# Last group of a two-layer block: squares chunk by chunk in four PSUM banks, tail by halves

### What is the reference?

```python
def reference(L0_attn_x, L0_attn_W, L0_attn_b, L0_ffn_w_up, L0_ffn_w_down):   # x: 8 groups of 512 tokens, 128 features
    x = L0_attn_x
    x = x + _L0_attn_ref(_layernorm(x, axis=-1), L0_attn_W, L0_attn_b)
    x = x + _L0_ffn_ref(_layernorm(x, axis=-1), L0_ffn_w_up, L0_ffn_w_down)
    return x

# _L0_attn_ref: q, k, v = split(x W^T + b); softmax(q k^T / 128, axis=1) v

def _ternary_linear(x, w):
    alpha = jnp.mean(jnp.abs(w))
    w_t = jnp.sign(w) * (jnp.abs(w) > 0.5 * alpha).astype(w.dtype)
    w_q = w + jax.lax.stop_gradient(w_t - w)
    d = x.shape[-1]
    rms = jnp.sqrt(jnp.sum(x * x, axis=-1, keepdims=True)) / jnp.sqrt(jnp.asarray(d, x.dtype))
    x_norm = x / (rms + EPS)
    return jnp.einsum('bsd,fd->bsf', x_norm, w_q)

# _L0_ffn_ref (128 -> 512 -> 128 features):
h = jax.nn.gelu(_ternary_linear(x, w_up), approximate=False)
return _ternary_linear(h, w_down)
```

### What does the change do?

For the last group alone, the passes for the squares are made chunk by chunk (`last_sum_squares`), each tile in a bank of its own (`psT`, `psS0`, `psS1`, `psQ`). The passes of chunk 0 for tiles 0 and 1 stand ahead of the down projection of the group before; the others stand behind it. The down projection of the last group writes tiles 0 and 1 to `psO`, and tiles 2 and 3 to the bank `psS2`, and signals each half. The roots (GpSimd, two columns at a time), the denominators (now VectorE), the reciprocals, the additions and the stores of the last group go by halves of its tokens. On VectorE two remainders of the last group now stand ahead of the diagonals of the group before, and two behind; the additions of that group are made two and two, around the diagonals of the last group.

```diff
--- before.py
+++ after.py
@@ -133,6 +133,10 @@
         rms = sb("rms", [P, TILES])
         rmsd = sb("rmsd", [P, TILES])
         rrms = sb("rrms", [P, TILES])
+        last_meansq = sb("last_meansq", [P, TILES])
+        last_rms = sb("last_rms", [P, TILES])
+        last_den = sb("last_den", [P, TILES])
+        last_rrms = sb("last_rrms", [P, TILES])

@@ -215,6 +219,12 @@
         rrms_ready = sem("rrms_ready")
         down_done = sem("down_done")
         x3_ready = sem("x3_ready")
+        last_q_done = sem("last_q_done")
+        last_meansq_ready = sem("last_meansq_ready")
+        last_rms_ready = sem("last_rms_ready")
+        last_den_ready = sem("last_den_ready")
+        last_rrms_ready = sem("last_rrms_ready")
+        last_x3_ready = sem("last_x3_ready")
         stored = sem("stored")
 
         EXP_SCALE, OUT_SCALE, M_SCALE, V_SCALE, T_UP, T_DN, NT_UP, NT_DN = range(8)
@@ -249,6 +259,10 @@
 
         def key_bank(n):
             return psO[:, :, :].rearrange("p t d -> p (t d)") if n < 2 else psT[:, :]
+
+
+        last_gram = [psT, psS[0], psS[1], psQ]
+        last_down = [psO, psS[2][:, :].rearrange("p (t d) -> p t d", t=TILES)]
 
         block = ctx.enter_context(nc.Block())
 
@@ -261,10 +275,14 @@
             sp.dma_start(ffn_w[:, 1, :], wdn_d).then_inc(dn_loaded, 16)
             for g in range(2, GROUPS):
                 sp.dma_start(x[:, g, :], x_v[g]).then_inc(x_loaded[g], 16)
-            for g in range(GROUPS):
+            for g in range(GROUPS - 1):
                 sp.wait_ge(x3_ready, g + 1)
                 sp.dma_start(out_v[g], x[:, g, :]).then_inc(stored, 16)
-            sp.wait_ge(stored, 16 * GROUPS)
+            sp.wait_ge(last_x3_ready, 1)
+            sp.dma_start(out_v[GROUPS - 1][:, 0:2 * D], x[:, GROUPS - 1, 0:2 * D]).then_inc(stored, 16)
+            sp.wait_ge(last_x3_ready, 2)
+            sp.dma_start(out_v[GROUPS - 1][:, 2 * D:], x[:, GROUPS - 1, 2 * D:]).then_inc(stored, 16)
+            sp.wait_ge(stored, 16 * (GROUPS + 1))
 
         @block.scalar
         def _(act):
@@ -462,7 +480,10 @@
                 root_meansq(s - 1)
                 if s + 3 < B_END:
                     roots(s + 3)
-            root_meansq(B_END - 1)
+            for half in range(2):
+                pool.wait_ge(last_meansq_ready, half + 1)
+                nc.gpsimd.tensor_tensor(last_rms[:, 2 * half:2 * half + 2], last_meansq[:, 2 * half:2 * half + 2],
+                                        p_half[:, 0, 0:2], ALU.pow).then_inc(last_rms_ready, 1)
 
         @block.vector
         def _(dve):
@@ -590,16 +611,41 @@
                 dve.wait_ge(rms_ready, g + 1)
                 nc.vector.reciprocal(rrms[:, :], rmsd[:, :]).then_inc(rrms_ready, 1)
 
-            def add_ffn(s):
+            def add_ffn(s, tiles=range(TILES)):
                 g = s - A_END
                 dve.wait_ge(rrms_ready, g + 1)
                 dve.wait_ge(down_done, g + 1)
                 out = down_bank(s)
-                for t in range(TILES):
+                for t in tiles:
                     last = nc.vector.scalar_tensor_tensor(
                         out=x[:, g, t * D:(t + 1) * D], in0=out[:, t, :], scalar=rrms[:, t:t + 1],
                         in1=x[:, g, t * D:(t + 1) * D], op0=ALU.mult, op1=ALU.add)
-                last.then_inc(x3_ready, 1)
+                if TILES - 1 in tiles:
+                    last.then_inc(x3_ready, 1)
+
+            def last_mean_square(half):
+                dve.wait_ge(last_q_done, half + 1)
+                for t in (2 * half, 2 * half + 1):
+                    last = nc.vector.scalar_tensor_tensor(
+                        out=on_diag[:, t, :], in0=last_gram[t][:, 0:P], scalar=S_H**-2 / F,
+                        in1=ident[:, :], op0=ALU.mult, op1=ALU.mult, accum_out=last_meansq[:, t:t + 1])
+                last.then_inc(last_meansq_ready, 1)
+
+            def add_last(half):
+                cols = slice(2 * half, 2 * half + 2)
+                dve.wait_ge(last_rms_ready, half + 1)
+                nc.vector.tensor_scalar(last_den[:, cols], last_rms[:, cols], RMS_EPS, S_H, ALU.add,
+                                        ALU.mult).then_inc(last_den_ready, 1)
+                dve.wait_ge(last_den_ready, half + 1)
+                nc.vector.reciprocal(last_rrms[:, cols], last_den[:, cols]).then_inc(last_rrms_ready, 1)
+                dve.wait_ge(last_rrms_ready, half + 1)
+                dve.wait_ge(down_done, GROUPS + half)
+                for t in (2 * half, 2 * half + 1):
+                    last = nc.vector.scalar_tensor_tensor(
+                        out=x[:, GROUPS - 1, t * D:(t + 1) * D], in0=last_down[half][:, t, :],
+                        scalar=last_rrms[:, t:t + 1],
+                        in1=x[:, GROUPS - 1, t * D:(t + 1) * D], op0=ALU.mult, op1=ALU.add)
+                last.then_inc(last_x3_ready, 1)
 
             nc.vector.memset(part[:, :], 0.0)
             nc.vector.memset(ones[:, :], 1.0)
@@ -706,8 +752,8 @@
             h_rest(A_END, 2)
             h_rest(A_END, 3)
             token_stats(A_END + 4)
-            for s in range(A_END + 1, B_END):
-                if s > A_END + 1 and s + 1 < B_END:
+            for s in range(A_END + 1, B_END - 1):
+                if s > A_END + 1:
                     x_rest(s + 1)
                 if s + 2 < B_END:
                     norm_reciprocal(s + 2)
@@ -726,9 +772,18 @@
                     add_attention(A_END - 1)
                 rms_reciprocal(s - 1)
                 add_ffn(s - 1)
-            mean_square(B_END - 1)
-            rms_reciprocal(B_END - 1)
-            add_ffn(B_END - 1)
+            h_rest(B_END - 1, 0)
+            h_rest(B_END - 1, 1)
+            mean_square(B_END - 2)
+            h_rest(B_END - 1, 2)
+            h_rest(B_END - 1, 3)
+            rms_reciprocal(B_END - 2)
+            add_ffn(B_END - 2, range(0, 2))
+            last_mean_square(0)
+            last_mean_square(1)
+            add_ffn(B_END - 2, range(2, TILES))
+            add_last(0)
+            add_last(1)
 
         @block.tensor
         def _(pe):
@@ -855,7 +910,26 @@
                         nc.tensor.matmul(out[:, t, :], hi, tern[:, 1, c * P:(c + 1) * P], start=(c == 0), stop=False)
                         last = nc.tensor.matmul(out[:, t, :], lo, tern_half[:, c * P:(c + 1) * P],
                                                 start=False, stop=(c == FC - 1))
+                    if s == B_END - 1 and t == 1:
+                        out = last_down[1]
+                        last.then_inc(down_done, 1)
                 last.then_inc(down_done, 1)
+
+            def last_sum_squares(c, tiles):
+
+                pe.wait_ge(hlo_ready, FC * (GROUPS - 1) + c + 1)
+                for t in tiles:
+                    if c == 0 and t == 3:
+                        pe.wait_ge(meansq_ready, GROUPS - 1)
+                    if c == 0 and t == 2:
+                        pe.wait_ge(hlo_ready, FC * (GROUPS - 1) + 2)
+                    out = last_gram[t][:, 0:P]
+                    hi = h_hi[:, (B_END - 1) % 2, c, t * P:(t + 1) * P]
+                    lo = h_lo[:, (B_END - 1) % 2, c, t * P:(t + 1) * P]
+                    nc.tensor.matmul(out, hi, hi, start=(c == 0), stop=False)
+                    last = nc.tensor.matmul(out, hi, lo, start=False, stop=(c == FC - 1))
+                    if c == FC - 1 and t % 2 == 1:
+                        last.then_inc(last_q_done, 1)
 
             pe.wait_ge(consts, 1)
             keep_warm(8)
@@ -906,10 +980,14 @@
                 if s == A_END + 1:
                     pe.wait_ge(tern_ready, 2)
                     pe.wait_ge(half_ready, 1)
+                if s == B_END - 1:
+                    last_sum_squares(0, (0, 1))
                 project_down(s - 1)
                 if s == A_END + 1:
                     weigh_whole(A_END - 1, range(2, TILES))
-            sum_squares(B_END - 1)
+            last_sum_squares(0, (2, 3))
+            for c in range(1, FC):
+                last_sum_squares(c, range(TILES))
             project_down(B_END - 1)
```

### What did one profiled run look like?

The page is one execution under the profiler, slowest core; times in us unless marked ns, Lnnn a source line. Parts: engine busy times, 40 slices in busy tenths (PEclk is TensorE's granted clock), DMA queues, the critical chain, the costliest instruction groups (busy, mean ns, idle before and its releaser), DMA issues.

```text
span 130.9 us, 3391 instructions
## 1 busy us (share of the span) xinstructions
PE 117.5 (90%) x1209; PEld 87.4 (67%) x1209; DVE 114.9 (88%) x413; ACT 87.5 (67%) x187; POOL 87.9 (67%) x149
## 2 busy tenths in 40 slices
PE   4987989999999999999998959999989899999660
PEld 1253546949587694956848735979786879779660
DVE  2898989799799998999989969799999999998842
ACT  3183394949869595985947899549767685969000
POOL 2449887198788979798896597664969698130330
PEclk9999999999999999999999999999999999999997
DMA  4892000000000000000000000002020202102022
GB/s 132 259 381 92 0 0 5 0 0 0 5 3 3 0 5 0 0 3 0 5 0 0 0 0 5 0 5 80 3 85 0 80 3 85 66 14 88 0 80 80
DMA packets 2896, 5.12 MB, mean 39 GB/s; under 512 B 448, under 2 KB 576, under 8 KB 2880
## 3 DMA queue, kind: packets, MB, share of 16 engines
q1 hardware_dynamic: 2736, 4.92, 10.5%
q10 hardware_dynamic: 144, 0.00, 0.1%
HBM read 2.82 MB, written 2.10 MB: 38 GB/s over the span
## 4 chain that ended last, share of the span: by engine, by line
DVE 39%; ACT 19%; issue 14%; PE 13%; POOL 10%; DMA 2%; DVEq 0%; POOLq 0%
ACT prob L318 10%; DVE psQ L530 7%; DVE xT_lo L506 5%; DVE bn L475 5%; DVE h_lo L572 4%; POOL rms L430 4%; ACT p_hi L324 4%; DVE x L599 3%; PE psO L810 3%; POOL xn L409 3%; DMA x<-in_x 2%; DVE mv L488 2%; DVE v_lo L550 2%; DVE on_diag L583 2%; DVE v_s L543 2%
## 5 line engine op out<-in xcount | busy, mean ns | idle before, releaser
L409 POOL TENSOR_SCALAR xn<-x,nmean,rstd 128x128 f32<-128x128 f32 x56 | 25.3, 464 | 8.7 <-DVE rstd L565 6.8
L318 ACT ACTIVATE prob<-psS,nbias,scl 128x512 f32<-128x512 f32 x32 | 24.5, 775 | 5.1 <-DVE nbias L535 4.9
L415 POOL TENSOR_TENSOR p_lo<-prob,p_hi 128x512 f16<-128x512 f32 x18 | 20.3, 1157 | 5.3 <-ACT p_hi L324 5.3
L572 DVE SCALAR_TENSOR_TENSOR h_lo<-h_hi,psS 128x512 f16<-128x512 f16 x32 | 20.7, 678 | 1.9 <-ACT h_hi L340 1.8
L530 DVE TENSOR_REDUCE psQ<-psS 128x1 f32<-128x512 f32 x32 | 20.7, 689 | 0.6 <-PE psS L780 0.6
L333 ACT ACTIVATE psS<-psS 128x512 f32<-128x512 f32 x32 | 17.7, 598 | 1.2 <-PE psS L825 1.2
L340 ACT ACTIVATE h_hi<-psS 128x512 f16<-128x512 f32 x32 | 17.7, 624 | 0.0
L430 POOL TENSOR_TENSOR rms<-meansq,p_half 128x4 f32<-128x4 f32 x8 | 8.1, 1006 | 12.5 <-DVE on_diag L583 12.5
L838 PE MATMUL psQ<-h_hi 128*128 128x128 f16 x128 | 15.2, 219 | 1.0 <-DVE h_lo L572 1.0
L475 DVE BATCH_NORM_STATS2 bn<-x 128x6 f32<-128x128 f32 x64 | 13.7, 277 | 1.9 <-DMA x<-in_x 1.9
L839 PE MATMUL psQ<-h_lo,h_hi 128*128 128x128 f16 x128 | 15.2, 219 | 0.0
(11 more groups left out here) (121 smaller groups left out, 329.1 us busy)
## 6 DMA issues: line engine op xcount, KB each, us to landing
x<-in_x SPq DMA_DIRECT2D x8, 256.0 KB, 5.7
out<-x SPq DMA_DIRECT2D x8, 256.0 KB, 2.0
ffn_w<-in_w_up_t SPq DMA_DIRECT2D x1, 256.0 KB, 4.7
ffn_w<-in_w_down_t SPq DMA_DIRECT2D x1, 256.0 KB, 5.2
w_nat<-in_w SPq DMA_DIRECT2D x1, 192.0 KB, 2.9
b_col<-in_b_cols ACTq DMA_DIRECT2D x1, 1.5 KB, 3.0
```

Of the source, the lines that this page charges most:

```text
L318: nc.scalar.activation(prob[:, s % 2, j, :], psS[j][:, :], ACT.Exp, bias=nbias[:, j:j + 1], scale=scl[:, EXP_SCALE:EXP_SCALE + 1], accum_o ...
L409: last = nc.gpsimd.tensor_scalar(xn[:, u, t * D:(t + 1) * D], x[:, n % GROUPS, t * D:(t + 1) * D], nmean[:, u, t:t + 1], rstd[:, u, t:t + ...
L415: nc.gpsimd.tensor_tensor(p_lo[:, s % 2, j, :], prob[:, s % 2, j, :], p_hi[:, s % 2, j, :], ALU.subtract).then_inc(plo_pool, 1)
L572: nc.vector.scalar_tensor_tensor(out=h_lo[:, s % 2, c, :], in0=h_hi[:, s % 2, c, :], scalar=-1.0 / S_H, in1=psS[c][:, :], op0=ALU.mult, op ...
```

### How fast was the old version?

| | before |
|---|---|
| time, median of 3 runs | 132.81 us (132.76 to 132.82) |
| time of the profiled execution | 132.7 us |
| its span in the trace | 130.9 us |
| granted TensorE clock, mean | 0.994 |
| busy share: PE, DVE, ACT, POOL | 90%, 88%, 67%, 67% |
| stores of `out` | 8, 256 KB each, median 2.0 us to landing |

### What was expected?

The prediction took the last group's tail, TensorE's gap and then a relay between engines, as the bound: 1.5 us from the earlier last addition plus 0.2 from the store make 1.7 us, so 131.1 us, range 130.7 to 131.8.

### Faster or slower?

The kernel now needs 1.7% less time.

The changed kernel takes 130.67 us (median of 4 runs, 130.59 to 130.91) against 132.81 us before: 2.14 us less. The ratio is 0.9833, with a 95% interval of 0.9806 to 0.986. The profiled execution took 130.68 us with a span of 128.9 us.

The account below looks back on a forecast made before the run.

Parts of the forecast that it names:

- Where the time was bound: Last group's tail: TensorE's 1.04 us gap, then a relay between engines; squares end near 123.55, about 1.0 us earlier.
- The pace over four banks: TensorE's squares of the last group: the other 28 passes run on without a gap at the old 0.056 us.
- GpSimd's root: Last group's power on GpSimd: estimated 0.7 us for two columns, both done near 125.5, mostly under VectorE's work.
- VectorE sets the pace: Last group's relay by halves: VectorE, not GpSimd or the down projection, sets the pace from 125.0 to 127.0.
- The stores in each other's way: End of kernel: three stores within about 2 us might hold each other up, the last landing after 3.3 us.
- The bad case: Stores delayed to 3.3 us, four-bank passes at half the pace, power 1.01 us at any width: about 133.3 us.
- the size of VectorE's chain: Last group, VectorE: sum 0.2, reciprocal 0.2, two additions 0.6, twice; last addition at 127.0 instead of 128.5, gaining 1.5 us.
- The second term too small: the store: Store behind the last addition: half the bytes, worth an estimated 0.2 of its 2.0 us.

### Why was the prediction right in direction and too small in size?

The main cause of the 2.14 us: VectorE waits far less in the last group's tail. By the view of its waits, the kernel before left it idle for 2.5 us there (1.4 for the root on GpSimd, 0.8 for the last squares, 0.3 for the squares of the group before), the changed one for 0.2 us, at the price of three small instructions (0.6 us). That is 1.7 us; counted from start to start of the instructions it is 1.83 us, where the traces show 1.82 us less for the stretch from the start of the last group's first remainder (`h_lo`) to the end of its last addition. The last store of half size gives 0.30 us more.

By parts, each run on the chip:

- The squares chunk by chunk, alone, took 0.90 us off (131.89 us against 132.79).
- The halves of root, additions and store, alone and with VectorE's old order of remainders, took 132.08 us. The kernel before scattered from 132.79 to 133.63 us in the same rounds, so the traces decide: 0.39 us off up to the last addition, and 0.3 behind it.
- Of that, 0.30 us is the smaller last store: one whole store put back into the changed kernel took 130.97 against 130.67 us.
- Moving the second remainder ahead of the diagonals of the group before brought 0.39 us on top of the halves alone.

These sum to 2.0 us, but they are not shares of the 2.14. The moved remainder shortened TensorE's gap, which the squares chunk by chunk close in either order; in the changed kernel it is worth an estimated 0.03 us (from the traces, not run). Squares and halves help each other instead: without the moved remainder they make 1.6 us one by one, 0.5 us short of the whole. With the squares alone, those of tiles 0 and 1 were there 4.34 us after the first remainder had started (their last pass started at 4.08, and the signal comes 0.26 us behind that), but VectorE had four additions to make first and started the diagonals after 4.88 us. With these additions made two and two it started them after 4.33 us.

How the steps of the prediction fared:

- **Where the time was bound.** The prediction named a gap of 1.04 us on TensorE and then a relay between engines, and put the end of the squares 1.0 us earlier. That holds: the gap is gone, and the squares ended (next instruction at 123.49) where it put them, near 123.55.
- **The pace over four banks.** It took the old 0.056 us for a pass; 28 passes took 1.56 us. Right.
- **GpSimd's root.** It estimated 0.7 us for two columns from 1.64 for eight and 1.01 for four. One took 0.70 us and the two together 1.36 us, the second ending at 125.43 against 125.5 predicted. Right, and the halving matters: with one root of four columns, behind all four diagonals, VectorE waited 0.60 us and the stretch to the last addition grew by 0.70 us.
- **VectorE sets the pace.** Right from the first diagonal at 123.47 to the end, where it waits for nothing. The first diagonal itself waited about 0.06 us for TensorE's squares. With the two deferred additions of the group before put back ahead of the diagonals, a wait of 0.39 us for the root opened.
- **The stores in each other's way**, the danger it named, did not come: both half stores landed in 1.7 us. The bad case that it added up from this, 133.3 us, is also too low by its own terms. Passes at half the pace add 1.6 us (28 of 0.056 us) and a landing of 3.3 us instead of 1.8 adds 1.5 us, so 131.1 becomes 134.2 us before the slower power is counted.
- **The step that failed: the size of VectorE's chain.** The prediction let VectorE finish the last group's sums, reciprocals and additions in 2.0 us, "125.0 to 127.0", behind the diagonals and two additions of the group before. With the later start of the last group (0.09 us) taken off, VectorE began them at 124.75 and ended at 126.68. The gain at the last addition was 1.82 us and not 1.5. Of the 0.3 missing, 0.2 lies ahead of the first diagonal. The prediction had the four diagonals done "by about 124.45", at 0.21 each, which starts them near 123.6, behind the end of all squares. They started at 123.47 (123.38 with the shift off): the first half needed only the passes of tiles 0 and 1, the last of which began at 123.21, and the diagonal followed 0.26 us behind it. The other 0.1 is that recorded durations were added end to end: two additions are recorded with 0.61 us, but the next instruction starts 0.52 us after their start, so a half took 0.92 us and not 1.0.
- **The second term too small: the store**, estimated at 0.2 and measured at 0.30 us (landing 1.7 instead of 2.0 us).

Together 1.7 + 0.3 + 0.1 = 2.1 us. The time of 130.67 us fell just under the range, which began at 130.7: its low side left no room for both small terms to err the same way.

The overlap in the rows is what the Trainium skill says in Perfetto Trace Analysis, section "Optimizing Scalar/DVE Operations": profiled latencies of VectorE are longer than the time the engine is busy, "since the write-acknowledgement half overlaps with the next instruction". The trace agrees in kind: a diagonal is recorded with 0.29 us and the next one starts after 0.21.

On the store, the rows show 0.30 us less for 128 KB less. The Trainium skill, DMA: Bandwidth & Descriptors, section "Anatomy of one DMA — SWDGE (gpsimd) path", splits a transfer into a fixed part and bytes / 436e9; an estimate from that for 128 KB is 0.30 us, and the difference measured here, on a hardware queue, agrees. Its fixed part of about 2.0 us, stated for GpSimd's path, does not fit this queue: the whole landing of 128 KB took 1.7 us here, and the measurement decides.

### What carries over to other kernels?

In a tail where engines hand over to each other, list the waits of the engine that ends last, and look for work that it owes anyway to lay over each one: here two additions of the group before covered a half root. With the squares in one go, one remainder also covered a wait of 0.3 us. Sum such a chain by the distance from start to start that the trace shows, not by recorded durations, and start each link at the signal that it really waits for. When a change is split for an experiment, look in the "rest" for reordered instructions: they can be a part of their own, here 0.39 us. And parts measured alone that nearly sum to the whole need not be its shares: here one of them counted a gap that another closes anyway, and this hid that the two others help each other.

### What did the runs show of the hardware?

- GpSimd's power was recorded with 0.70 us for two columns, 1.01 for four and 1.64 for eight (128 partitions, float32). From these I estimate 0.16 us for a column beside a fixed part of about 0.38 us. Two halves, 1.36 us from start to end, take 0.35 us more of GpSimd than one whole.
- A store of 128 KB landed in 1.7 us where 256 KB took 2.0 us, with another store issued about 0.9 us earlier on the same queue (125.87 and 126.80 for the two halves).
- A VectorE instruction that waits for nothing starts before the recorded end of the one in front: 0.21 us after the start of a diagonal recorded with 0.29 us, 0.26 us after that of an addition recorded with 0.34 us.
- Passes that change the PSUM bank every two instructions run at the same 0.056 us as passes that stay in one.
